# The first group's squared terms taken from the transposed rows, and the tower's first relu moved ahead of the squaring on ScalarE

## The chip, the cores and the metric

The kernel runs on one core of one Trainium2 chip. The metric is the device time of one execution in microseconds. The time before is the median of three executions. All data are 32-bit floats, which TensorE takes in two passes: one matmul of the code is two records in the profile.

## What is computed

2048 rows each look up 32 vectors of 16 numbers, one in each of 32 tables. Three cross layers follow, with H = 64 outputs per coordinate, and then a small tower:

```python
x0 = e                                   # [B=2048, M=32, D=16]
xk = x0
for W in (W0, W1, W2):                   # W0 [32,32,64], W1 and W2 [32,64,64]
    xk = relu(einsum('bmd,bhd,mhk->bkd', x0, xk, W))
    outs.append(sum(xk, axis=2))         # [B, 64]
h = concatenate([*outs, dense_ctx], axis=1)       # [B, 208]
h = relu(h @ W_top1 + b_top1)            # 512
h = relu(h @ W_top2 + b_top2)            # 256
y = h @ W_top3                           # [B, 1]
```

In layer 0 both factors are x0, so the product of fields m and h appears twice and is computed once, with the two weights added. The 32 squares (m = h) have no partner and are a term of their own.

## The kernel before

The 2048 rows are 16 groups (g) of 128. A group's 16 coordinates are 4 chunks of 4 coordinates, 512 columns (coordinate, row) each, and the chunks are two pairs, p = 0 and 1. c is the chunk in the pair.

The five engines run programs of their own, in the order in which they are written out, and meet in counting semaphores:

- **GpSimd (POOL)** issues 32 indirect DMAs for each group, two groups ahead (`look_up`), and makes some product blocks in SBUF (`zp`, three buffers): the four of layer 0 of the next group (`layer0`, L319) and the last block of steps 4g+1, 4g+2 (half of it) and 4g+4 (`last_block`, L332). In groups 14 and 15 `last_block` is whole and also serves step 4g+3.
- **TensorE (PE)** transposes the rows of the next group into the PSUM tile `stage` (L377), contracts product blocks with weights into three PSUM banks of `acc` (`contract`, L443; `layer0`, L401; `squares`, L416), and runs the tower on `stage` (`mlp1` L454 and L455, `mlp2` L464, `mlp3` L471).
- **ScalarE (ACT)** moves the transposed rows to SBUF (`x0_out`, L512), squares them by chunk (`square`, L516), copies each finished layer as relu tiles for the next one (`xk_tiles`, L537 and L543, and L551 for GpSimd's blocks), takes results to `zs` (`take`, L559) and does the relus of the tower (`h1_out` L578, `h2_out` L586).
- **VectorE (DVE)** multiplies x0 with the xk tiles (`products`, L669, blocks of 128x2048), adds the coordinates (`add_coordinates`, L696) and the two chunks of a pair (`add_chunks`, L705, three adds of 64x128 with both inputs in SBUF).
- **SyncE (SP)** issues the loads. The transposed rows go to a scratch in DRAM twice (`x0_copy`), and come back in other orders: `rep` (L221), `x0_b` (row copies, L233, L250, L254) and, by chunk, `sq` (L248 for group 0, L276 for the others).

Each group has four steps s = 4g to 4g+3: layers 1 and 2, for p = 0 and 1. A step's contraction has four parts, j = 0 to 3, of 16 matmul records each.

**The start.** In group 0 VectorE makes the layer 0 blocks (`first_layer0`: L680 in four pieces of 128x1024 for p = 0, L686 for p = 1). The loads are shared between SP's queue and ScalarE's queue (`first_loads`: x0_b rows t = 0 and 2 on ScalarE's, 1 and 3 on SP's). SP issues rep, then `sq`, then rows t = 1 and 3. The order on PE is layer0(0, 0), then squares(0), then step 0. ScalarE makes the first xk tiles when squares(0) is done.

**The tower in a group.** The tower of group g-1 runs inside group g. PE's order is contract(4g+1), mlp1(g-1), contract(4g+2), mlp2(g-1), layer0(g+1, 0), contract(4g+3) with squares(g+1) behind its first part, mlp3(g-1), layer0(g+1, 1). mlp2 waits for `h1_ready`, which `h1_out` sets. layer0(g+1, 0) writes bank 0 of `acc` and waits for xk_tiles(4g+3) and take(g, 1, 1), which read that bank. ScalarE's order in the same stretch is:

```python
xk_tiles(4 * g + 2)
take(g, 1, 0)
if g + 1 < G:
    square(g + 1)          # waits for the load of sq
xk_tiles(4 * g + 3)        # waits slot by slot for VectorE
take(g, 1, 1)
if g > 0:
    h1_out(g - 1)
take(g, 2, 0)
```

Of the kernel before, what the change touches and what calls it, by code (L numbers as in the profile page):

```python
# [13 lines left out]
G = B // P  # L14
# [32 lines left out]
def build(nc, dense_t, ids, tables, w0_a, w0_b, w0_squares, w1, w2, wt1, bt1, wt2, bt2, wt3, out):  # L47
    x0_dram = nc.dram_tensor("x0_scratch", [2, ROWS, PAIRS, 2, N], F32, kind="Internal").ap()
    ctx = ExitStack()
    with ctx:  # L50
# [3 lines left out]
        def sem(name):  # L54
# [14 lines left out]
        w_sq = sb("w_sq", [P, 2, H])  # L69
        w_cin = sb("w_cin", [P, 2, KT, H])  # L70
# [52 lines left out]
            (w0_s, w0_a), (w0_t, w0_b), (w_sq, w0_squares), (w_cin[:, 0], w1), (w_cin[:, 1], w2),  # L123
# [44 lines left out]
        def block_at(b):  # L168

            return z[:, (dve_made[b] - 1) % ZR]  # L170

        def pool_block_at(b):
            return zp[:, (pool_made[b] - 1) % PR]
# [16 lines left out]

        def x0_copy(g, copy):
            return x0_dram[g % 2, M * copy:M * (copy + 1)].rearrange("m pr c n -> (m pr c) n")

        def rep_copy(g, p):

            first = x0_dram[g % 2, 19, p:p + 1]
            src = bass.AP(first.tensor, first.offset, [[ROW, M], [4 * ROW, 4], [1, 2 * N]])
            return rep[:, p].rearrange("p c n -> p (c n)"), src

        def chunk_copy(g):  # L200

            first = x0_dram[g % 2, 0]
            return sq[:], bass.AP(first.tensor, first.offset, [[N, CHUNKS], [ROW, M], [1, N]])

        def row_copy(g, p, i, t):

            at, loads = half_of(g, p, i)
            first = x0_dram[g % 2, T * i + t, p:p + 1]
            src = bass.AP(first.tensor, first.offset, [[ROW, M], [0, 4], [1, 2 * N]])
            return x0_b[:, at, t].rearrange("p c n -> p (c n)"), src  # L210
# [4 lines left out]
        def _(sp):  # L215
# [19 lines left out]
            def load_dense(g):  # L235
                if g >= 2:
                    sp.wait_ge(h1_done, g - 1)
                sp.dma_start(mlp_in[H:H + D, 1 + g % 2], dense_t[g]).then_inc(dense_loaded[g % 2], DMA)

            def first_front():  # L240

                sp.wait_ge(x0_in_sbuf, 1)
                sp.dma_start(x0_copy(0, 0), x0_t[:]).then_inc(x0_stored, DMA)
# [12 lines left out]
            def front(g):  # L256
                sp.wait_ge(x0_in_sbuf, g + 1)
                if g >= 2:

                    sp.wait_ge(x0_by_chunk, DMA * (g - 1))  # L260
# [9 lines left out]
                for copy in range(2):  # L270
                    sp.dma_start(x0_copy(g, copy), x0_t[:]).then_inc(x0_stored, DMA)
# [3 lines left out]
                sp.wait_ge(squares_done, g)  # L275
# [18 lines left out]
        def _(pool):  # L294
            def look_up(g, fields):
# [17 lines left out]
            def layer0(g, p):  # L313
# [54 lines left out]
        def _(pe):  # L368
            def transposes(g):
# [5 lines left out]
                by_coord = looked_up[:, g % 2].rearrange("p (mc q) -> p q mc", q=DC)  # L375
# [415 lines left out]
```

## Time and profile before

| | |
|---|---|
| median of 3 executions | 1221.29 us (1219.85 to 1223.13) |
| the profiled execution's own time | 1223.06 us |
| its span in the profile | 1221.3 us |
| PE busy | 1117.0 us, 91% |
| DVE busy | 1121.7 us, 92% |
| ACT busy | 715.5 us, 59% |
| POOL busy | 954.0 us, 78% |

The time of an execution holds the span and 1.8 us around it. PEld is TensorE's loading of weights, which overlaps its matmuls. SPq and ACTq rows are DMAs that these engines issue, and their duration is that of issuing. Busy time is averaged over the start, the body of groups and the end, which have different limits. An idle time in brackets is that of the engine just before the instruction, with what ended it.

### The profile page before, as it was taken

To read this page: it belongs to the slowest core of one execution; us is meant where nothing else is said; L and a number is where in the kernel's file an instruction comes from. 1 tells how busy PE (TensorE), PEld (TensorE's weight loads), DVE (VectorE), ACT (ScalarE), POOL (GpSimd) and SP (SyncE) were. 2 spreads that over 40 slices of the span, in tenths; PEclk is the share of its full clock that TensorE was granted. 3 is DMA by queue.
4 is the path that set the end of the run, shared out by engine and by line. 5 is a ranking of instruction groups with operands and counts; after the bars stand their busy time and mean duration, and the time that the engine had idled before them with its cause. 6 is when DMAs were issued, how large, how long until landed. Compare 5 with 4: busy or idle time off the path is not lost.

```text
span 1221.3 us, 14708 instructions
## 1 busy us (share of the span) xinstructions
PE 1117.0 (91%) x5376; PEld 411.6 (34%) x5376; DVE 1121.7 (92%) x580; ACT 715.5 (59%) x1249; POOL 954.0 (78%) x626
## 2 busy tenths in 40 slices
PE   0168999999999999999999999999999999999997
PEld 0013334333333333333333333333333333333343
DVE  0069999999999999999999999999999999998991
ACT  0026565765766576665756676576657666575761
POOL 7776887888888888888898888888888888837320
PEclk9989999999999999999999999999999999999998
DMA  3464625364553525464362536455362546436000
GB/s 91 128 219 133 204 68 188 100 202 142 158 187 85 181 97 187 143 192 153 121 201 70 184 117 201 142 156 189 82 195 89 184 143 193 152 117 219 1 1 0
DMA packets 67014, 171.49 MB, mean 140 GB/s; under 512 B 14368, under 2 KB 23344, under 8 KB 66944
## 3 DMA queue, kind: packets, MB, share of 16 engines
q1 hardware_dynamic: 49232, 161.87, 37.4%
q0 software_dynamic: 16384, 4.23, 5.8%
q10 hardware_dynamic: 1328, 4.47, 1.0%
q8 instruction: 43, 0.70, 0.2%
q14 instruction: 27, 0.22, 0.1%
HBM read 162.11 MB, written 8.40 MB: 140 GB/s over the span
## 4 chain that ended last, share of the span: by engine, by line
PE 53%; DVE 25%; ACT 9%; issue 8%; DMA 3%; POOL 2%; SPq 0%; DVEq 0%; ACTq 0%
PE acc L443 38%; DVE z L669 23%; PE acc L401 8%; ACT xk L543 5%; PE stage L464 3%; POOL looked_up L303 2%; ACT zs L559 1%; PE acc L416 1%; DMA sq<-x_scratch 1%; DMA x_b<-x_scratch 1%; ACT h L578 1%; DVE zvec L696 1%; PE stage L377 1%; PE stage L471 1%; ACT xk L537 0%
## 5 line engine op out<-in xcount | busy, mean ns | idle before, releaser
L669 DVE TENSOR_TENSOR z<-x_b,xk 128x2048 f32<-128x2048 f32 (+1 forms) x477 | 1039.3, 2244 | 10.6 <-ACT xk L537 10.4
L443 PE MATMUL acc<-z,w_cin 128*64 128x512 f32 x3764 | 899.1, 595 | 14.9 <-DVE z L669 10.4
L303 POOL DMA_INDIRECT looked_up<-tbl,idx x512 | 489.6, 956 | 148.8 <-issue 144.1
L443 PEld LDWEIGHTS acc<-z,w_cin 128*64 128x64 f32 x3764 | 291.6, 137 | 590.3 <-issue 557.6
L543 ACT ACTIVATE xk<-acc 32x512 f32<-32x512 f32 x512 | 288.8, 564 | 76.4 <-DVE z L669 69.9
L319 POOL TENSOR_TENSOR zp<-x_b,rep 128x2048 f32<-128x2048 f32 x60 | 272.9, 4573 | 15.4 <-PE acc L401 5.2
L537 ACT ACTIVATE xk<-acc 64x512 f32<-64x512 f32 x256 | 145.9, 570 | 209.1 <-PE acc L416 81.5
L332 POOL TENSOR_TENSOR zp<-x_b,xk_pool 128x2048 f32<-128x2048 f32 (+1 forms) x48 | 191.1, 3982 | 70.7 <-ACT xk_pool L551 28.6
L559 ACT ACTIVATE zs<-acc 128x512 f32<-128x512 f32 x96 | 104.8, 1128 | 89.6 <-DVE zvec L696 65.3
L443 PE MATMUL acc<-zp,w_cin 128*64 128x512 f32 x332 | 150.3, 592 | 0.0
L551 ACT ACTIVATE xk_pool<-acc 32x512 f32<-32x512 f32 x192 | 113.2, 590 | 2.9
L401 PE MATMUL acc<-zp,w_s 128*64 128x512 f32 x480 | 109.7, 599 | 0.0
L696 DVE TENSOR_REDUCE zvec<-zs 128x128 f32<-128x1024 f32 x48 | 57.8, 1205 | 11.6 <-ACT zs L559 11.6
L464 PE MATMUL stage<-h,wt_s 128*128 128x128 f32 x256 | 37.6, 307 | 19.1 <-ACT h L578 19.1
L377 PE MATMUL stage<-ident,looked_up 128*128 128x128 f32 x64 | 12.3, 317 | 44.1 <-DMA looked_up<-tbl,idx 44.1
L680 DVE TENSOR_TENSOR z<-x_b,rep 128x1024 f32<-128x1024 f32 x4 | 4.8, 1224 | 51.7 <-DMA x_b<-x_scratch 51.7
L401 PEld LDWEIGHTS acc<-zp,w_s 128*64 128x64 f32 x480 | 32.2, 137 | 57.6 <-issue 56.0
L516 ACT ACTIVATE sq<-sq 128x512 f32<-128x512 f32 x16 | 10.1, 631 | 67.7 <-DMA sq<-x_scratch 67.7
L443 PEld LDWEIGHTS acc<-zp,w_cin 128*64 128x64 f32 x332 | 45.5, 137 | 0.0
L464 PEld LDWEIGHTS stage<-h,wt_s 128*128 128x128 f32 x256 | 34.3, 216 | 32.6 <-ACT h L578 32.6
L512 ACT ACTIVATE x_t<-stage 128x512 f32<-128x512 f32 x16 | 9.7, 605 | 43.9 <-PE stage L377 43.9
L454 PE MATMUL stage<-mlp_in,wt_s 128*128 128x128 f32 x128 | 27.4, 296 | 3.9 <-issue 3.9
(24 smaller groups left out, 201.6 us busy)
## 6 DMA issues: line engine op xcount, KB each, us to landing
x_b<-x_scratch SPq DMA_DIRECT2D x248, 512.0 KB, 7.5
rep<-x_scratch SPq DMA_DIRECT2D x32, 512.0 KB, 8.4
looked_up<-tbl,idx POOLq DMA_INDIRECT x512, 2.4
x_scratch<-x_t SPq DMA_DIRECT2D x31, 256.0 KB, 2.4
x_b<-x_scratch ACTq DMA_DIRECT2D x8, 512.0 KB, 14.7
sq<-x_scratch SPq DMA_DIRECT2D x16, 256.0 KB
w_cin<-w SPq DMA_DIRECT2D x2, 512.0 KB, 4.6
wt_s<-wt SPq DMA_DIRECT2D x1, 512.0 KB, 6.2
```

The source lines that it names most:

```text
L303: pool.indirect_dma_start(out=looked_up[:, g % 2, m * D:(m + 1) * D], out_offset=None, in_=tables[m], in_offset=bass.IndirectOffsetOnAxis( ...
L319: nc.gpsimd.tensor_tensor(pool_block_at((g, p, "l0", c)), x0_b[:, at, :, c], rep[:, p, c].unsqueeze(1).to_broadcast([P, T, N]), ALU.mult,) ...
L332: nc.gpsimd.tensor_tensor(pool_block_at((s, 3, 1))[:, first:T], x0_b[:, at, first:T, 1], xk_pool[:, pool_copy(s) % 2].unsqueeze(1).to_broa ...
L401: last = nc.tensor.matmul(to[H * c:H * (c + 1)], w0_s[:, t], rows_of((g, p, "l0", c), t), start=(p == 0 and t == 0), stop=(p == 1 and t == ...
L443: last = nc.tensor.matmul(to[H * c:H * (c + 1)], w_cin[:, layer - 1, k], rows_of((s, j, c), u), start=(k == 0), stop=(k == KT - 1))
L464: last = nc.tensor.matmul(stage[:, cols], wt2_s[:, k, cols], h1[:, k], start=(k == 0), stop=(k == F1 // P - 1))
L537: last = nc.scalar.activation(xk[first:first + H, c], src[H * c:H * (c + 1)], ACT.Relu)
L543: last = nc.scalar.activation(xk[32 * q:32 * q + 32, 2 + c], src[first:first + 32], ACT.Relu)
L551: last = nc.scalar.activation(xk_pool[32 * q:32 * q + 32, n % 2], src[first:first + 32], ACT.Relu)
L559: nc.scalar.activation(zs[:, :, DC * p:DC * (p + 1)].rearrange("p b q -> p q b"), acc[:, BANK[layer][p]].rearrange("p (q b) -> p q b", q=D ...
L669: nc.vector.tensor_tensor(block_at((s, j, c))[:, 0:last], x0_b[:, at, 0:last, c], xk[:, 2 * arr + c].unsqueeze(1).to_broadcast([P, last, N ...
L696: nc.vector.tensor_reduce(zvec[:, layer], zs[:], AX.X, ALU.add).then_inc(zvec_ready, 1)
```

## The change

Three things change what is executed:

1. **Squares of group 0.** ScalarE squares `stage` straight into `sq` after it has issued its copy of x0_t to DRAM. The chunk load of `sq` is gone for group 0. The squared rows lie as (field, chunk) on 128 partitions, so there are four weight matrices `w_sq_first` of 128x64, one for each chunk, with zeros in the rows of the other chunks. They are one more weight load of 128 KB in SP's queue, with the other weights.
2. **Their matmuls.** In group 0 `layer0(0, p)` begins with two matmuls on `w_sq_first`, and `squares(0)` is gone: its four matmuls of 64 rows, which came last, are four of 128 rows, two ahead of each pair's products. `xk_tiles(0)` then waits for layer0(0, 0), and the counts of `squares_done` and `x0_by_chunk` are one lower throughout.
3. **ScalarE's order.** `h1_out(g - 1)` stands directly behind take(g, 1, 0), ahead of square(g + 1), xk_tiles(4g+3) and take(g, 1, 1).

The rest writes sizes as functions of the group (`SIZES`, `cols(g)`, `FIRST`). `SIZES` is 16 times 128, so all shapes, the number of groups and the addresses inside the tiles are those of before.

```diff
+        w_sq_first = sb("w_sq_first", [P, CHUNKS, H])
...
-            (w0_s, w0_a), (w0_t, w0_b), (w_sq, w0_squares), (w_cin[:, 0], w1), (w_cin[:, 1], w2),
+            (w0_s, w0_a), (w0_t, w0_b), (w_sq, w0_squares), (w_sq_first, w0_squares_first), (w_cin[:, 0], w1), (w_cin[:, 1], w2),
...
                 for p in range(PAIRS):
                     load_rep(0, p)
-                    if p == 0:
-                        sp.dma_start(*chunk_copy(0)).then_inc(x0_by_chunk, DMA)
                     for t in (1, 3):
...
+                if g == 0:
+                    pe.wait_ge(sq_ready, 1)
+                    for c in range(2):
+                        nc.tensor.matmul(
+                            to[H * c:H * (c + 1)], w_sq_first[:, 2 * p + c], sq[:, 0:cols(0)], start=True, stop=False)
                 if g + p > 0:
                     blocks_ready((g, p, "l0", 0), (g, p, "l0", 1))
...
-                            start=(p == 0 and t == 0), stop=(p == 1 and t == T - 1))
+                            start=(g > 0 and p == 0 and t == 0), stop=(t == T - 1 and (g == 0 or p == 1)))
...
             layer0(0, 0)
-            squares(0)
...
             def square(g):
-                act.wait_ge(x0_by_chunk, DMA * (g + 1))
-                nc.scalar.activation(sq[:], sq[:], ACT.Square).then_inc(sq_ready, 1)
+                n = cols(g)
+                if g == 0:
+                    nc.scalar.activation(sq[:, 0:n], stage[:, 0:n], ACT.Square).then_inc(sq_ready, 1)
+                else:
+                    act.wait_ge(x0_by_chunk, DMA * g)
+                    nc.scalar.activation(sq[:, 0:n], sq[:, 0:n], ACT.Square).then_inc(sq_ready, 1)
...
                 take(g, 1, 0)
+                if g > 0:
+                    h1_out(g - 1)
                 if g + 1 < G:
                     square(g + 1)
                 xk_tiles(4 * g + 3)
                 take(g, 1, 1)
-                if g > 0:
-                    h1_out(g - 1)
                 take(g, 2, 0)
...
                 act.wait_ge(x0_in_sbuf, 1)
-                act.dma_start(x0_copy(0, 1), x0_t[:]).then_inc(x0_stored, DMA)
+                act.dma_start(*x0_copy(0, 1)).then_inc(x0_stored, DMA)
+                square(0)
                 act.wait_ge(x0_stored, 2 * DMA)
```

## Rows read from the trace of the kernel before

**Rows 1.** Busy time of each engine, the page's first part.

```profile
PE 1117.0 (91%) x5376; PEld 411.6 (34%) x5376; DVE 1121.7 (92%) x580; ACT 715.5 (59%) x1249; POOL 954.0 (78%) x626
```

**Rows 2.** Sum and mean over ten stretches, one for each group from 135 to 834 us.

```profile
sum 699.00, PE 686.25 PEld 249.49 DVE 698.73 ACT 445.07 POOL 598.21; mean PE 68.62 PEld 24.95 DVE 69.87 ACT 44.51 POOL 59.82
```

**Rows 3.** Timeline of DVE: start us, us, instruction, [idle before <-releaser].

```profile
73.87 8.88 DVE L669 TENSOR_TENSOR z<-x_b,xk 128x2048 f32<-128x2048 f32 x4 [4.76 <-ACT xk L537]
...
598.66 1.34 DVE L705 TENSOR_TENSOR mlp_in<-zvec,zcross 64x128 f32<-64x128 f32 x3
...
1086.69 0.88 DVE L705 TENSOR_TENSOR mlp_in<-zvec,zcross 64x128 f32<-64x128 f32 x3
...
1128.39 15.47 DVE L669 TENSOR_TENSOR z<-x_b,xk 128x2048 f32<-128x2048 f32 x7 [5.60 <-ACT xk L537]
...
1187.86 6.66 DVE L669 TENSOR_TENSOR z<-x_b,xk 128x2048 f32<-128x2048 f32 x3
1206.15 1.22 DVE L696 TENSOR_REDUCE zvec<-zs 128x128 f32<-128x1024 f32 x1 [11.64 <-ACT zs L559]
```

**Rows 4.** Timeline of POOL.

```profile
100.95 4.59 POOL L332 TENSOR_TENSOR zp<-x_b,xk_pool 128x2048 f32<-128x2048 f32 x1 [4.25 <-ACT xk_pool L551]
...
333.06 9.10 POOL L319 TENSOR_TENSOR zp<-x_b,rep 128x2048 f32<-128x2048 f32 x2 [1.13 <-issue]
...
594.65 4.57 POOL L332 TENSOR_TENSOR zp<-x_b,xk_pool 128x2048 f32<-128x2048 f32 x1
...
664.19 4.58 POOL L332 TENSOR_TENSOR zp<-x_b,xk_pool 128x2048 f32<-128x2048 f32 x1
```

**Rows 5.** Timeline of all engines at the start, 49 to 91 us.

```profile
49.38 0.62 SPq L248 DMA_DIRECT2D sq<-x_scratch  x1
...
62.44 0.63 ACT L516 ACTIVATE sq<-sq 128x512 f32<-128x512 f32 x1 [16.61 <-DMA sq<-x_scratch]
...
64.95 2.36 DVE L680 TENSOR_TENSOR z<-x_b,rep 128x1024 f32<-128x1024 f32 x2 [8.75 <-DMA x_b<-x_scratch]
...
66.24 5.30 PE L401 MATMUL acc<-z,w_s 128*64 128x512 f32 x12 [7.91 <-DVE z L680]
...
67.88 1.22 DVE L680 TENSOR_TENSOR z<-x_b,rep 128x1024 f32<-128x1024 f32 x1 [0.56 <-DMA x_b<-x_scratch]
...
71.47 1.09 PE L416 MATMUL acc<-sq,w_sq 64*64 64x512 f32 x8
...
87.30 3.65 PE L401 MATMUL acc<-z,w_s 128*64 128x512 f32 x16 [0.21 <-DVE z L686]
```

**Rows 6.** DMA queue of SP from 56 to 62 us: packets, MB, share.

```profile
q1 hardware_dynamic: 260, 0.86, 46.9%
```

**Rows 7.** Timeline of ACT and PE in group 4, 400 to 419 us.

```profile
400.13 0.39 PE L455 MATMUL stage<-mlp_in,wt_s 80*128 80x128 f32 x2
...
403.69 0.63 ACT L516 ACTIVATE sq<-sq 128x512 f32<-128x512 f32 x1 [2.41 <-DMA sq<-x_scratch]
...
414.25 1.10 ACT L559 ACTIVATE zs<-acc 128x512 f32<-128x512 f32 x1
...
416.30 2.05 PE L464 MATMUL stage<-h,wt_s 128*128 128x128 f32 x16 [1.67 <-ACT h L578]
```

**Rows 8.** Timeline of PE and ACT in groups 14 and 15.

```profile
1112.16 0.59 PE L443 MATMUL acc<-zp,w_cin 128*64 128x512 f32 x1
...
1113.36 1.11 ACT L559 ACTIVATE zs<-acc 128x512 f32<-128x512 f32 x1
...
1115.41 3.46 PE L464 MATMUL stage<-h,wt_s 128*128 128x128 f32 x16 [2.65 <-ACT h L578]
...
1184.39 0.59 PE L443 MATMUL acc<-zp,w_cin 128*64 128x512 f32 x1
...
1187.42 3.68 PE L464 MATMUL stage<-h,wt_s 128*128 128x128 f32 x16 [2.44 <-ACT h L578]
```

**Rows 9.** Stretch after TensorE's idle time: busy us (instructions), PEclk, DMA share, GB/s.

```profile
1116.00:1120.00 4.00, 4.00 (x20) 3.11 (x21) 4.00 (x3) 1.14 (x1) 1.49 (x1) 0.60 0.86 300
```

More of the change, by code:

```diff
@@ L13 @@
 B, M, D, H = 2048, 32, 16, 64
-G = B // P
+SIZES = [P] * (B // P)
+G = len(SIZES)
+FIRST = [sum(SIZES[:g]) for g in range(G)]
 N = 512
@@ L189, in pool_copy, with cols, of_chunk, of_x0 @@
             return COPY_STEPS.index(s) + 1
+        def cols(g):
+            return DC * SIZES[g]
+        def of_chunk(rows, g, c):
+            return rows[..., c * cols(g):(c + 1) * cols(g)]
+        def of_x0(g, first, dims):
+            start = x0_dram[g % 2, first:first + 1]
+            return bass.AP(start.tensor, start.offset, dims)
         def x0_copy(g, copy):
-            return x0_dram[g % 2, M * copy:M * (copy + 1)].rearrange("m pr c n -> (m pr c) n")
+            n = cols(g)
+            return of_x0(g, copy * M * CHUNKS * n, [[n, P], [1, n]]), x0_t[:, 0:n]
         def rep_copy(g, p):
-            first = x0_dram[g % 2, 19, p:p + 1]
-            src = bass.AP(first.tensor, first.offset, [[ROW, M], [4 * ROW, 4], [1, 2 * N]])
-            return rep[:, p].rearrange("p c n -> p (c n)"), src
+            n, row = cols(g), CHUNKS * cols(g)
+            return rep[:, p, 0:2 * n], of_x0(g, 19 * row + 2 * p * n, [[row, M], [4 * row, 4], [1, 2 * n]])
         def chunk_copy(g):
-            first = x0_dram[g % 2, 0]
-            return sq[:], bass.AP(first.tensor, first.offset, [[N, CHUNKS], [ROW, M], [1, N]])
+            n, row = cols(g), CHUNKS * cols(g)
+            return sq[:, 0:n], of_x0(g, 0, [[n, CHUNKS], [row, M], [1, n]])
         def row_copy(g, p, i, t):
+            n, row = cols(g), CHUNKS * cols(g)
             at, loads = half_of(g, p, i)
-            first = x0_dram[g % 2, T * i + t, p:p + 1]
-            src = bass.AP(first.tensor, first.offset, [[ROW, M], [0, 4], [1, 2 * N]])
-            return x0_b[:, at, t].rearrange("p c n -> p (c n)"), src
+            src = of_x0(g, (T * i + t) * row + 2 * p * n, [[row, M], [0, 4], [1, 2 * n]])
+            return x0_b[:, at, t, 0:2 * n], src
         block = ctx.enter_context(nc.Block())
@@ L270, in front @@
                 for copy in range(2):
-                    sp.dma_start(x0_copy(g, copy), x0_t[:]).then_inc(x0_stored, DMA)
+                    sp.dma_start(*x0_copy(g, copy)).then_inc(x0_stored, DMA)
                 sp.wait_ge(x0_stored, 2 * DMA * (g + 1))
@@ L471, in mlp3 @@
                     last = nc.tensor.matmul(
-                        stage[0:1, 0:P], wt3_s[:, k:k + 1], h2[:, k], start=(k == 0), stop=(k == F2 // P - 1))
+                        stage[0:1, 0:r], wt3_s[:, k:k + 1], h2[:, k, 0:r], start=(k == 0), stop=(k == F2 // P - 1))
                 last.then_inc(y_done, 1)
@@ L569, in cross @@
                     other = H - first
-                    last = nc.scalar.activation(zcross[first:first + H, tile], zvec[other:other + H, layer], ACT.Copy)
+                    last = nc.scalar.activation(
+                        zcross[first:first + H, tile, 0:SIZES[g]], zvec[other:other + H, layer, 0:SIZES[g]], ACT.Copy)
                 last.then_inc(zcross_ready, 1)
@@ L592, in y_out @@
                     act.wait_ge(out_stored, DMA * g)
-                nc.scalar.activation(y_s[:], stage[0:1, 0:P], ACT.Copy).then_inc(y_ready, 1)
+                r = SIZES[g]
+                nc.scalar.activation(y_s[:, 0:r], stage[0:1, 0:r], ACT.Copy).then_inc(y_ready, 1)
                 act.wait_ge(y_ready, g + 1)
-                act.dma_start(out[g].rearrange("r one -> one r"), y_s[:]).then_inc(out_stored, DMA)
+                act.dma_start(out[FIRST[g]:FIRST[g] + r].rearrange("r one -> one r"), y_s[:, 0:r]).then_inc(out_stored, DMA)
             def iteration(g):
@@ L637, in _ @@
             first_loads()
-            square(0)
             act.wait_ge(weights_loaded, WEIGHTS)
@@ L756 @@
     of_chunk = (row // M % 2)[:, None] == np.arange(2)
+    square_first = row // CHUNKS
+    of_chunk_first = (row % CHUNKS)[:, None] == np.arange(CHUNKS)
+    by_group = np.zeros((P, G, M), np.int32)
+    for g in range(G):
+        by_group[:SIZES[g], g] = np.asarray(ids)[FIRST[g]:FIRST[g] + SIZES[g]]
     def tiles(w):
```

132 lines of the change are left out of this document (78 added, 54 removed).

## The prediction, made before the changed kernel was seen

> **What bounds the kernel now.** I read the shares of busy time first. Two engines are above 90%, PE and DVE, and POOL is at 78% [rows 1]. That decides nothing, so I cut the body into ten stretches of one group each. PE works 68.62 us of a mean of 69.90, DVE 69.87 [rows 2]: in the body DVE never stands still, and PE has 1.3 us to spare in each group.
>
> The timeline of DVE says whether its busy time is its own. Its first cross product starts at 73.87. After that it is idle at two places of any size, 5.60 us ahead of 1128.39 and 11.64 us ahead of 1206.15 [rows 3]. But the three small adds of L705 take 0.88 us at 1086.69 and 1.34 us at 598.66 [rows 3]. At 598.66 POOL is in the middle of a product that lasts from 594.65 to 599.22 [rows 4], and DVE's adds get through only behind it. So 0.46 us of DVE's time there is a wait for POOL. POOL's product comes again after 69.54 us (664.19 less 594.65) [rows 4], which is the period, and DVE alone would need 69.54 - 0.46 = 69.08. In the body POOL's program is the wall, DVE is 0.5 us behind it, PE 0.9 us. Now and then POOL waits as well, as the 1.13 us ahead of 333.06 for a group's loads [rows 4].
>
> The start is a chain of loads. DVE's second piece waits 8.75 us for row t = 1 and starts at 64.95, the fourth starts at 67.88; PE ends layer0(0, 0) at 66.24 + 5.30 = 71.54 and the squares at 71.47 + 1.09 = 72.56 [rows 5], and DVE's 73.87 hangs on that, with 4.76 us of idle time [rows 3].
>
> The end is another machine. No group is looked up any more, POOL has room, and both idle times of DVE follow a TensorE that stood still for `h1_out`: 2.65 us ahead of 1115.41 and 2.44 us ahead of 1187.42 [rows 8]. The change moves just this relu.
>
> **The change part by part.**
>
> *The squares of group 0, matmuls.* They leave the place behind layer0(0, 0): 72.56 - 71.54 = 1.0 us on the chain. Two of the new matmuls stand ahead of layer0(0, 0), where PE has nothing to do until the first piece of DVE: nothing. The other two stand ahead of layer0(0, 1): 4 records at 3.65 / 16 = 0.23 us are 0.9 us, of which 0.21 us of idle time there [rows 5] hides some, so xk_tiles(1) comes up to 0.7 us later against the rest. DVE has four blocks of 2.2 us to make (8.88 / 4 [rows 3]) before it needs these tiles. I take 0; without that cover it costs 0.7.
>
> *The load of sq.* SP's queue loses 0.262 MB ahead of row t = 1. From 56 to 62 us that queue moved 0.86 MB [rows 6], so 0.143 MB/us, and the load is worth 0.262 / 0.143 = 1.8 us. From below: if ScalarE's queue takes the freed turns, or another row is late next, 0. From above: the load is 128 rows of 2 KB among rows of 4 KB, and counted by packets (260 in 6 us [rows 6]) it is 128 / 43.3 = 3.0 us. I take 1.8, which is how rows 6 price a byte. Behind t = 1 the pieces t = 2 (1.2 us) and t = 3 follow; t = 3 is in the same queue behind the same load and moves by the same. Row t = 2 lies in the other queue and is late next if it had landed just before 64.95. The Trainium skill (DMA: Bandwidth & Descriptors, "Queues, rings and completion order") says that each DMA engine takes turns between the rings, a packet at a time. By it the freed turns belong to SP's own ring while both have work, so 1.8 to 3.0 us and not 0.
>
> *The square itself* now reads `stage`. It costs 0.63 us as the old one [rows 5] and lies in ScalarE's wait for the stores of x0_t to land: 0. The extra weight load of 128 KB lies under the 32 lookups of group 0, long ahead of 49 us: 0.
>
> *Does the start's 2.8 us reach the end?* DVE has no idle time between 73.87 and the end of group 14, so it passes the gain on if POOL moves too. POOL's first product waits 4.25 us for ScalarE's copy of the tiles of step 1 [rows 4]; up to 4.25 us it moves with the others. The loads of group 1 start from ScalarE's x0_out, which moves too. So 2.8 us pass through.
>
> *The relu in the body.* In group 4 mlp1 ends at 400.13 + 0.39 = 400.52 and ScalarE waits for sq until 403.69, 2.41 us of it idle [rows 7]. The four relus (0.95 us, from take's end at 415.35 to mlp2's start at 416.30 [rows 7]) fit in there: 0 for the tiles behind them. PE's wait of 1.67 us goes, since mlp2 no longer waits; layer0(g+1, 0) waits for take(g, 1, 1) at 415.35 and follows at once. PE gets ahead by that and then waits for DVE's blocks instead. POOL's program has nothing in it that comes earlier. I take 0 for the 13 groups of the body. From below 0 too, since nothing comes later; from above the 0.46 us of DVE in each of 13 groups, 6 us, if POOL were not the wall, and some of the waits like the 1.13.
>
> *The relu in group 14.* contract(58) ends at 1112.16 + 0.59 = 1112.75. mlp2 can start there and takes 2.05 us as in group 4 [rows 7], to 1114.80. take(14, 1, 1) ends at 1114.47 [rows 8], so layer0(15, 0) starts at 1114.80. Before it was 1115.41 + 3.46 = 1118.87 [rows 8]: 4.1 us. Of these 1.4 are that mlp2 ran 3.46 us; behind the idle time the granted clock of 1116 to 1120 was 0.60 [rows 9], a mix of its two levels, 1.2 and 2.4 GHz; in group 4 the same records took 2.05 us behind a shorter idle time. squares(15), the tiles of step 60 and DVE's 1128.39 follow. DVE's idle time of 5.60 us [rows 3] covers it all. If the clock still falls, 2.7 are left.
>
> *The relu in group 15.* contract(62) ends at 1184.39 + 0.59 = 1184.98. mlp2 then ends at 1187.03 instead of 1187.42 + 3.68 = 1191.10 [rows 8]: 4.1 us, for contract(63) and all that follows, and on top of group 14's, since PE ends later than DVE here: DVE's last block is ready at 1187.86 + 6.66 = 1194.52 and DVE then waits 11.64 us for PE [rows 3]. DVE's blocks are late next: three quarters of contract(63), 3 x 3.65 us as 16 such records took in rows 5, bring PE from 1187.03 to 1198.0, behind 1194.52. So all 4.1 count; 2.4 if the clock falls.
>
> **The sum.** 1.0 + 1.8 + 4.1 + 4.1 = 11.0 us off a span of 1221.3: 1210.3. The profiled execution took 1223.06, so 1212.1 on its own scale. It stood 1.8 us above the median of 1221.29, from which the sum gives 1210.3. I say 1210.5.
>
> **The rivals.**
>
> - *The body gets faster too.* The wall is DVE's or PE's own work and POOL's is stretched by them. For it: the three periods lie within 1 us. Against it: the adds wait for POOL in the body and not at 1086.69. It gives 1210.5 less 6: 1204.5. Chance 0.10.
> - *The start's gain is lost at the adds.* If POOL doesn't move with DVE (its lookups are counted from time 0), DVE only runs sooner into POOL's product. The 4.25 us speak against it. 1213.3. Chance 0.10. The Trainium skill (SBUF — State Buffer, "SBUF: two separate sides") says that a DVE instruction with two SBUF inputs and a GpSimd one that reads SBUF shut each other out for a whole instruction. By it DVE waits for the whole rest of the product, so a lead over POOL is never kept: this rival, if POOL stands still. The 1.34 against 0.88 us agree with that.
> - *One of the two gains at the end is missing,* as some other wait holds PE at the same place (take(14, 1, 1) is only 0.3 us ahead of the new start). 1214.5. Chance 0.10.
> - *Neither is there.* Only the start: 1218.5. Chance 0.05.
> - *Slower: the relu blocks ScalarE.* h1_out waits for mlp1, and behind it now stand square(g+1), xk_tiles(4g+3) and two takes. mlp1 may come 403.69 - 400.52 - 0.95 = 2.2 us later than in group 4 before the square moves; each us beyond the slack that the tiles have themselves is a us of DVE in 14 groups. One us of it makes 1210.5 + 14 = 1224.5. It decides where PE lags DVE by more than that, and PE lags less with the change, not more. Chance 0.05.
>
> The forecast has 0.60. Its own range is 1208 (3.0 for the load, a wait of POOL gone) to 1213.5 (the clock falls both times). The range 1205 to 1216 takes in most of the first three rivals.
>
> 0.3%, 3.7 us, is about what a measurement of this kernel can tell from no change. Faster: 0.60 + 0.10 + 0.10 + 0.10 is 0.90, less 0.03 for causes not thought of: 0.87. Same 0.08, slower 0.05.
>
> **What would show it.** DVE's first cross product at 71.1 and no idle PE behind layer0(0, 0). The period of POOL's product still 69.5, the adds of L705 still 1.3 to 1.4 us. No wait of PE for L578 in groups 1 to 14, mlp2 2.05 us in groups 14 and 15. DVE's idle time ahead of step 60 1.5 us instead of 5.60, and from DVE's last block to the end of contract(63) 4.1 us less. It would be wrong if ScalarE's wait for mlp1 showed up ahead of L578, if POOL's period moved, or if the x0_b rows came at 64.95 as before.

## The result: 19.0 us faster, and the forecast 7.3 us too high

The changed kernel takes 1203.24 us (median of 4, 1202.39 to 1204.72) against 1222.21 us for the kernel before (median of 4, 1219.85 to 1223.50). The ratio is 0.9855, with a 95% interval of 0.9837 to 0.9874, so the change is clear of the noise. The forecast was 1210.5, with a range down to 1205. The direction was right and the size was not: 19.0 us came where 11 were forecast.

The profiled execution of the changed kernel took 1202.48 us with a span of 1200.7, so 20.6 us of span went. The first part of the page (busy time, share, instructions) tells almost nothing of that. Against [rows 1] each engine has the same count of instructions, and the busy time of PE, DVE, ACT and POOL moves by under 3 us. What went is waiting.

```profile
PE 1114.9 (93%) x5376; PEld 418.6 (35%) x5376; DVE 1119.4 (93%) x580; ACT 718.1 (60%) x1249; POOL 953.4 (79%) x626
```

Where the waiting went is read from DVE's timeline after (start us, us, instruction, idle time before it). L724, L712, L750 and L741 are the old L680, L669, L705 and L696.

```profile
55.07 1.23 DVE L724 TENSOR_TENSOR z<-x_b,rep 128x1024 f32<-128x1024 f32 x1 [41.88 <-DMA x_b<-x_scratch]
58.17 2.52 DVE L724 TENSOR_TENSOR z<-x_b,rep 128x1024 f32<-128x1024 f32 x2 [1.87 <-DMA x_b<-x_scratch]
61.18 1.23 DVE L724 TENSOR_TENSOR z<-x_b,rep 128x1024 f32<-128x1024 f32 x1 [0.49 <-DMA x_b<-x_scratch]
66.06 8.88 DVE L712 TENSOR_TENSOR z<-x_b,xk 128x2048 f32<-128x2048 f32 x4 [3.65 <-ACT xk L574]
...
1113.88 15.47 DVE L712 TENSOR_TENSOR z<-x_b,xk 128x2048 f32<-128x2048 f32 x7 [1.33 <-ACT xk L574]
...
1187.50 1.22 DVE L741 TENSOR_REDUCE zvec<-zs 128x128 f32<-128x1024 f32 x1 [7.51 <-ACT zs L597]
```

Set beside [rows 3], this gives the account of the span:

| stretch | before | after | gain | forecast |
|---|---|---|---|---|
| start, up to DVE's first cross product | 73.87 | 66.06 | 7.8 | 2.8 |
| from there to DVE's idle time in group 14 | to 1122.79 | to 1112.55 | 2.4 | 0 |
| that idle time | 5.60 | 1.33 | 4.3 | 4.1 |
| up to 1206.15 / 1187.50 (wait of 11.64 / 7.51) | | | 4.1 | 4.1 |
| last tower, from there to the end | 15.1 | 13.2 | 2.0 | 0 |

1122.79 is 1128.39 less its 5.60 us of idle time, 1112.55 is 1113.88 less 1.33.

Most of the miss lies in the first row. DVE's second piece of layer 0 starts at 58.17 and not at 64.95 [rows 5]. The load of `sq` had cost 6.8 us, and not 1.8.

What TensorE does with it, in PE's timeline of the changed kernel:

```profile
47.19 1.98 PE L421 MATMUL acc<-sq,w_sq_first 128*64 128x512 f32 x4 [1.82 <-ACT sq L549]
...
59.45 5.31 PE L429 MATMUL acc<-z,w_s 128*64 128x512 f32 x12 [1.12 <-DVE z L724]
...
79.62 1.04 PE L421 MATMUL acc<-sq,w_sq_first 128*64 128x512 f32 x4
...
1101.94 2.05 PE L494 MATMUL stage<-h,wt_s 128*128 128x128 f32 x16
...
1170.40 2.05 PE L494 MATMUL stage<-h,wt_s 128*128 128x128 f32 x16
...
1195.49 2.05 PE L494 MATMUL stage<-h,wt_s 128*128 128x128 f32 x16 [1.23 <-ACT h L617]
```

The first squares start at 47.19, eight microseconds ahead of the first piece. layer0(0, 0) ends at 59.45 + 5.31 = 64.76, and ScalarE's first xk tile starts at 64.88. The second layer of the tower (L494, the old L464) has no wait ahead of it in groups 14 and 15 and takes 2.05 us in both, where [rows 8] had 3.46 and 3.68 us behind waits of 2.65 and 2.44. The group of L494 over the whole kernel says the same for all groups: its one wait is the 1.2 us in the last tower (x | busy, mean ns | idle before it).

```profile
L494 PE MATMUL stage<-h,wt_s 128*128 128x128 f32 x256 | 32.8, 281 | 1.2 <-ACT h L617 1.2
```

POOL, the wall of the body, came along. These are its rows after, to be read against [rows 4]:

```profile
96.42 4.55 POOL L354 TENSOR_TENSOR zp<-x_b,xk_pool 128x2048 f32<-128x2048 f32 x1
...
111.00 9.07 POOL L340 TENSOR_TENSOR zp<-x_b,rep 128x2048 f32<-128x2048 f32 x2
...
584.76 4.58 POOL L354 TENSOR_TENSOR zp<-x_b,xk_pool 128x2048 f32<-128x2048 f32 x1
...
654.32 4.58 POOL L354 TENSOR_TENSOR zp<-x_b,xk_pool 128x2048 f32<-128x2048 f32 x1
```

The period is 654.32 - 584.76 = 69.56 us, as before. The 4.25 us that POOL had waited ahead of 100.95 are gone, and this alone would have let only 4.5 us through (100.95 to 96.42). POOL had a second wait behind it. This row of before is that wait, and it has no wait in the rows above:

```profile
118.36 9.08 POOL L319 TENSOR_TENSOR zp<-x_b,rep 128x2048 f32<-128x2048 f32 x2 [2.94 <-DMA x_b<-x_scratch]
```

From 118.36 to 111.00 are 7.4 us: together the two waits covered nearly the whole gain of the start.

### The profile page after: what moved, and what is told of

It reads as the page before. It is cut to its first block, busy times and chain, and to the rows that moved or that the text cites. A ratio compares the mean times of both kernels' runs of the same rounds, so it can differ in the third digit from the quotient of the medians.

```text
span 1200.7 us, 14707 instructions
## 1 busy us (share of the span) xinstructions
PE 1114.9 (93%) x5376; PEld 418.6 (35%) x5376; DVE 1119.4 (93%) x580; ACT 718.1 (60%) x1249; POOL 953.4 (79%) x626
## 4 chain that ended last, share of the span: by engine, by line
PE 56%; DVE 29%; issue 10%; POOL 2%; ACT 2%; DMA 1%; DVEq 0%; SPq 0%; ACTq 0%
PE acc L470 44%; DVE z L712 27%; PE acc L429 6%; PE stage L494 3%; POOL looked_up L324 2%; DVE zvec L741 2%; PE stage L483 1%; PE acc L443 1%; ACT xk L574 1%; PE stage L484 1%; DMA x_b<-x_scratch 1%; DVE z L731 0%; DMA x_scratch<-x_t 0%; PE stage L400 0%; DMA looked_up<-tbl,idx 0%
## 5 line engine op out<-in xcount | busy, mean ns | idle before, releaser
L712 DVE TENSOR_TENSOR z<-x_b,xk 128x2048 f32<-128x2048 f32 (+1 forms) x477 | 1039.1, 2241 | 5.2 <-ACT xk L574 5.0
L470 PEld LDWEIGHTS acc<-z,w_cin 128*64 128x64 f32 x3764 | 300.2, 138 | 588.8 <-issue 559.6
L354 POOL TENSOR_TENSOR zp<-x_b,xk_pool 128x2048 f32<-128x2048 f32 (+1 forms) x48 | 191.0, 3979 | 66.2 <-ACT xk_pool L588 24.5
L741 DVE TENSOR_REDUCE zvec<-zs 128x128 f32<-128x1024 f32 x48 | 57.7, 1202 | 7.5 <-ACT zs L597 7.5
L724 DVE TENSOR_TENSOR z<-x_b,rep 128x1024 f32<-128x1024 f32 x4 | 4.9, 1225 | 44.3 <-DMA x_b<-x_scratch 44.2
L494 PEld LDWEIGHTS stage<-h,wt_s 128*128 128x128 f32 x256 | 29.8, 191 | 13.7 <-issue 12.2
L494 PE MATMUL stage<-h,wt_s 128*128 128x128 f32 x256 | 32.8, 281 | 1.2 <-ACT h L617 1.2
L400 PEld LDWEIGHTS stage<-ident,looked_up 128*128 128x128 f32 x64 | 9.1, 210 | 57.6 <-issue 57.6
```

The lines of the kernel that those rows point to most:

```text
L354: nc.gpsimd.tensor_tensor(pool_block_at((s, 3, 1))[:, first:T], of_chunk(x0_b[:, at, first:T], s // 4, 1), xk_pool[:, pool_copy(s) % 2, 0: ...
L470: last = nc.tensor.matmul(to[H * c:H * (c + 1)], w_cin[:, layer - 1, k], rows_of((s, j, c), u), start=(k == 0), stop=(k == KT - 1))
L494: last = nc.tensor.matmul(stage[:, i * P:i * P + r], wt2_s[:, k, f], h1[:, k, 0:r], start=(k == 0), stop=(k == F1 // P - 1))
L712: nc.vector.tensor_tensor(block_at((s, j, c))[:, 0:last], of_chunk(x0_b[:, at, 0:last], s // 4, c), xk[:, 2 * arr + c, 0:n].unsqueeze(1).t ...
L741: nc.vector.tensor_reduce(zvec[:, layer, 0:SIZES[g]], zs[:, 0:SIZES[g]], AX.X, ALU.add).then_inc(zvec_ready, 1)
```

## The experiments

All times are medians, with the lowest and the highest; ratios are to runs of the kernel before on the same chip.

### 1 and 2: each half of the change alone

`e1_squares_only` is the changed kernel with ScalarE's order put back:

```diff
-                if g > 0:
-                    h1_out(g - 1)
                 if g + 1 < G:
                     square(g + 1)
                 xk_tiles(4 * g + 3)
                 take(g, 1, 1)
+                if g > 0:
+                    h1_out(g - 1)
```

> The changed kernel with ScalarE's order of before (h1_out behind take(g, 1, 1)); the squares of group 0 stay changed. Theory: the start (7.8 us at DVE's first cross product, 73.87 to 66.06) and the 2.4 us by which the body is shorter both come from the squares, and the relu gives only the end. Then it is 10 us faster than before, near 1212, and the end of it shows TensorE's waits of 2.5 us ahead of the tower's second layer in groups 14 and 15 again. Rival: the body's 2.4 us come from the relu; then 7.8 us faster, near 1214.5, and GpSimd's last product of step 4g+1 in group 9 is 7.8 us, not 9.9 us, ahead of that of before.

Measured: 1213.32 us (1210.28 to 1215.90), ratio 0.9931 (0.9906 to 0.9957), span 1212.9. The second piece comes at 58.15 and the first cross product at 65.38, so the whole gain of the start belongs to the squares. The body is not shorter in this trace: DVE's idle time of group 14 begins 1049.1 us behind that cross product, where the kernel before has 1048.9 and the changed one 1046.5.

```profile
1120.08 15.47 DVE L712 TENSOR_TENSOR z<-x_b,xk 128x2048 f32<-128x2048 f32 x7 [5.62 <-ACT xk L574]
```

The waits of PE at the end are back:

```profile
1107.09 3.30 PE L494 MATMUL stage<-h,wt_s 128*128 128x128 f32 x16 [2.66 <-ACT h L617]
...
1179.12 3.62 PE L494 MATMUL stage<-h,wt_s 128*128 128x128 f32 x16 [2.45 <-ACT h L617]
```

`e2_relu_only` is the kernel before with the two lines of `h1_out` moved as in the change, and nothing else.

> The kernel before with h1_out moved behind take(g, 1, 0), nothing else. Theory: the two waits of TensorE at the end go, 4.1 us each, 8.2 us in all, near 1214; up to 2 us more if TensorE's clock is back at the full level sooner in the last group's tower, as in the changed kernel. GpSimd's period stays 69.5 us. Rival (the relu also makes the body shorter by 2.4 us): near 1211.5.

Measured: 1212.39 us (1211.62 to 1213.86), ratio 0.9925 (0.9901 to 0.9949), span 1212.1. DVE's timeline has the start of before and both gains at the end:

```profile
65.16 2.36 DVE L680 TENSOR_TENSOR z<-x_b,rep 128x1024 f32<-128x1024 f32 x2 [9.22 <-DMA x_b<-x_scratch]
...
74.50 2.29 DVE L669 TENSOR_TENSOR z<-x_b,xk 128x2048 f32<-128x2048 f32 x1 [5.59 <-ACT xk L537]
...
1125.24 15.47 DVE L669 TENSOR_TENSOR z<-x_b,xk 128x2048 f32<-128x2048 f32 x7 [1.32 <-ACT xk L537]
...
1198.86 1.22 DVE L696 TENSOR_REDUCE zvec<-zs 128x128 f32<-128x1024 f32 x1 [7.50 <-ACT zs L559]
```

5.60 - 1.32 = 4.3 and 11.64 - 7.50 = 4.1 us: the relu's two terms, alone. Here the body takes 1049.4 us. So the 2.4 us by which it is shorter in the changed kernel are in neither half's trace, and neither side of the expectation of e1 holds. The two halves add up within the noise: 1221.32 - 1213.32 = 8.0 us for e1 and 1221.32 - 1212.39 = 8.9 us for e2 are 16.9 of the 19.0, and each ratio is uncertain by about 3 us.

### 3 and 4: the same bytes in two patterns

What made the load of `sq` dear? One theory says its bytes or its packets. The other says its pattern. It reads four chunks as [4, 32, 512]. In this theory the length of the slowest dimension decides over how many DMA engines a transfer is spread. Four of the sixteen would get all of it, and be late with their share of every row of x0_b behind it. `e3_chunk_load` puts a load of 256 KB into the changed kernel at the old place, into a tile that nobody reads. `e4_spread_load` reads the same 256 KB as [128, 512].

```diff
                     load_rep(0, p)
+                    if p == 0:
+                        sp.dma_start(spare[:], of_x0(0, 0, [[N, CHUNKS], [ROW, M], [1, N]])).then_inc(spare_loaded, DMA)
                     for t in (1, 3):
```

> The changed kernel with a load of 256 KB in the chunk pattern of before ([4 chunks, 32 fields, 512]) put back behind rep in SyncE's queue, into a tile that nothing reads. Theory A (the load's pattern puts it on few of the 16 DMA engines, which then are late with their part of every row behind it): the second piece of DVE starts near 65 us again instead of 58.17, and the kernel loses 5 to 7 us against the changed one, near 1209. Theory B (the load costs its bytes, as predicted): 1.8 us, near 1205. Theory C (it is the place of the square, not the load, that gave the start): no loss. The Trainium skill (DMA: Bandwidth & Descriptors, 'Why a DMA increments its semaphore by 16 and not by 1') says that the number of engines is the largest one up to 16 that divides the slowest dimension of both sides, here 4; that is theory A.

e4 differs from e3 in one line:

```diff
-                        sp.dma_start(spare[:], of_x0(0, 0, [[N, CHUNKS], [ROW, M], [1, N]])).then_inc(spare_loaded, DMA)
+                        sp.dma_start(spare[:], of_x0(0, 0, [[N, P], [1, N]])).then_inc(spare_loaded, DMA)
```

> As the run with the chunk pattern put back, same place, same 256 KB in pieces of 2 KB, but read as 128 rows one behind the other ([128, 512]) instead of [4, 32, 512]. Theory A (few engines): the loss is only that of bytes or packets, the second piece of DVE starts 1 to 3 us behind 58.17, and the kernel is 1 to 3 us slower than the changed one, near 1205. Rival (pieces of 2 KB or the place in the queue are what costs): the same loss as with the chunk pattern, near 1209.

Measured: e3 1209.77 us (1208.90 to 1210.62), ratio 0.9906 (0.9882 to 0.9930); e4 1205.35 us (1204.75 to 1206.85), ratio 0.9868 (0.9844 to 0.9891). DVE's timeline of e3, with the idle time that the load makes:

```profile
65.86 2.43 DVE L729 TENSOR_TENSOR z<-x_b,rep 128x1024 f32<-128x1024 f32 x2 [9.82 <-DMA x_b<-x_scratch]
```

And of e4:

```profile
58.92 2.36 DVE L729 TENSOR_TENSOR z<-x_b,rep 128x1024 f32<-128x1024 f32 x2 [2.95 <-DMA x_b<-x_scratch]
```

Against 58.17 without a load, and 57.75 in another execution of the changed kernel, the spread load costs 0.8 to 1.2 us and the chunk load 7.7 to 8.1. Bytes, number of pieces (128 of 2 KB), queue and place are the same in both, so 65.86 - 58.92 = 6.9 us belong to the pattern. (The medians are only 4.4 us apart. In these two traces 2.4 us are made up in the body, where DVE's small adds take 20.6 us in e3 and 23.0 in e4. That sum differs between executions, as shown under e5 to e7.) The Trainium skill ("DMA: Bandwidth & Descriptors", section "Why a DMA increments its semaphore by 16 and not by 1", under how many engines) says that the number of engines is the largest up to 16 that divides both slowest dimensions: 4 for e3, 16 for e4. The two runs agree with it.

The windows show how little one sees of this while other loads are under way. From 58 to 60 us both have every engine busy by the DMA share (the last column but one), and yet e4 moves 415 GB/s and e3 297. The second row of each is the end of group 0's loads. First e3:

```profile
58.00:60.00 2.00, 0.07 (x2) 0.00 (x0) 0.00 (x0) 0.00 (x0) 1.39 (x3) 1.00 1.04 297
...
78.00:80.00 2.00, 1.93 (x6) 0.78 (x8) 2.00 (x1) 1.20 (x3) 1.39 (x3) 0.50 0.32 117
```

Then e4:

```profile
58.00:60.00 2.00, 0.00 (x0) 0.00 (x0) 1.08 (x1) 0.00 (x0) 1.39 (x3) 1.00 1.03 415
...
78.00:80.00 2.00, 2.00 (x12) 0.68 (x10) 2.00 (x1) 0.00 (x0) 1.70 (x2) 1.00 0.06 4
```

At the end the averages do tell the two apart. In e3 a remainder runs on at a share near a quarter: 0.32 from 78 to 80, and 0.26 at 98 GB/s from 79 to 80. Four of sixteen would be 0.25. In e4 the share goes from 0.52 (76 to 77) to 0.01 (77 to 78) at once. The kernel before has the same remainder (0.33, then 0.26 at 85 GB/s, from 78 to 80), the changed kernel has none. Which DMA engine a packet ran on, the trace doesn't say, so that it was four of them stays a conclusion from the two runs, this remainder and that rule. One more thing differs: e3 reads its pieces of 2 KB from DRAM in steps of 8 KB, e4 one behind the other. No run separates this, but the rows of x0_b are read in steps of 8 KB too, and come early in e4.

### 8: the chunk load behind the rows

`e8_chunk_load_later` is the kernel before, with the chunk load issued behind the rows instead of ahead of them.

```diff
                     load_rep(0, p)
-                    if p == 0:
-                        sp.dma_start(*chunk_copy(0)).then_inc(x0_by_chunk, DMA)
                     for t in (1, 3):
                         ...
+                    if p == 0:
+                        sp.dma_start(*chunk_copy(0)).then_inc(x0_by_chunk, DMA)
```

> The kernel before with one line moved: group 0's load of sq in chunk order is issued behind rows t = 1 and 3 of p = 0 instead of ahead of them. Theory (few engines carry it, so what is queued behind it is late and not what is ahead): the second piece of DVE starts near 58.5 instead of 64.95, sq is squared near 64 and the squares follow at about 65 to 66, and the kernel gains 4 to 6 us, near 1216.5. Rival (the load costs wherever it is, as it takes its share of the engines): under 2 us.

Measured: 1221.93 us (1219.42 to 1223.83), ratio 1.0010 (0.9997 to 1.0024). The gain that I expected did not come. The rows came early, and `sq` late, as the timelines of DVE and ScalarE show:

```profile
57.97 2.48 DVE L680 TENSOR_TENSOR z<-x_b,rep 128x1024 f32<-128x1024 f32 x2 [2.12 <-DMA x_b<-x_scratch]
...
73.88 2.29 DVE L669 TENSOR_TENSOR z<-x_b,xk 128x2048 f32<-128x2048 f32 x1 [11.95 <-ACT xk L537]
```

```profile
69.91 0.63 ACT L516 ACTIVATE sq<-sq 128x512 f32<-128x512 f32 x1 [24.20 <-DMA sq<-x_scratch]
```

layer0(0, 0) ended at 64.47 (its last group of matmuls is 59.25 + 5.22), and then PE waited 6.12 us for the squares at 70.59. Behind this wait its granted clock was at the lower level (0.50 from 68 to 72 us), and the squares took 1.98 us instead of 1.09 [rows 5]. ScalarE could square 19.4 us after the issue of the load at 50.53. The rows ahead of the load came as early as without it (57.97 against 58.17), and the load itself was late: whatever stands second pays. Both orders were now tried in the kernel before, and neither helps; another pattern (e9), or no load, does.

### 9: another pattern and nothing else

`e9_before_spread` is the kernel before, with all sixteen loads of `sq` as [128, 512] and weights masked by chunk, so that the matmuls of the squares have 128 rows. It still loads `sq` in group 0 and keeps the old order on PE and ScalarE.

```diff
-        w_sq = sb("w_sq", [P, 2, H])
+        w_sq = sb("w_sq", [P, CHUNKS, H])
...
-            return sq[:], bass.AP(first.tensor, first.offset, [[N, CHUNKS], [ROW, M], [1, N]])
+            return sq[:], bass.AP(first.tensor, first.offset, [[N, P], [1, N]])
...
-                        rows = slice(H * p, H * (p + 1))
...
-                            acc[H * c:H * (c + 1), BANK[0][p]], w_sq[rows, c], sq[rows],
+                            acc[H * c:H * (c + 1), BANK[0][p]], w_sq[:, 2 * p + c], sq[:],
```

> The kernel before with its order of work, and only the pattern of the loads of sq changed: 128 rows one behind the other, so 16 DMA engines in place of 4, with masked weights and 4 matmuls of 128 rows in squares(g). Theory: group 0's sq is there before the rows t = 1 and 3, which come near 59, and DVE's first cross product starts near 68 (66 and the squares' 1 to 2 us on the chain) instead of 73.87; 5 to 6 us faster than before, plus up to 2 us of the body's waits for loads: 1213 to 1216. Rival (it was the squares' leaving the chain and not the pattern that gave the start): under 2 us.

Measured: 1212.28 us (1211.54 to 1213.05), ratio 0.9925 (0.9908 to 0.9941). The pattern alone gives 9.8 us on the same chip (before: 1222.12). DVE:

```profile
59.24 2.36 DVE L679 TENSOR_TENSOR z<-x_b,rep 128x1024 f32<-128x1024 f32 x2 [2.95 <-DMA x_b<-x_scratch]
...
68.07 8.88 DVE L668 TENSOR_TENSOR z<-x_b,xk 128x2048 f32<-128x2048 f32 x4 [4.93 <-ACT xk L536]
```

`sq` was squared at 55.95, before the second piece, and the eight matmul records behind layer0(0, 0) take 1.94 us there. Of the 7.8 us of the start, 73.87 - 68.07 = 5.8 are the pattern. The other 2.0 (68.07 to 66.06) are almost all the squares' matmuls, which end at 66.79, 1.8 us behind layer0(0, 0). That layer ends at 65.02 in e9 and at 64.76 in the changed kernel, though its rows come 1.1 us sooner there. The other 4 of the 9.8 us lie behind the start: the body is 4.6 us shorter than in the trace of the kernel before, and POOL's waits for a group's loads went (below).

### 5, 6 and 7: the loads in the body

The chunk load comes again in each group, fifteen times. Do these loads cost anything in the body? `e5_no_chunk_loads` squares the transposed rows in every group, as the change does in the first. `e6_all_spread` keeps the loads in the spread pattern. `e7_changed_again` is the changed kernel without an edit, beside them.

```diff
-                sp.dma_start(*chunk_copy(g)).then_inc(x0_by_chunk, DMA)
...
-                            acc[H * c:H * (c + 1), BANK[0][p], 0:cols(g)], w_sq[rows, c], sq[rows, 0:cols(g)],
+                            acc[H * c:H * (c + 1), BANK[0][p], 0:cols(g)], w_sq_first[:, 2 * p + c], sq[:, 0:cols(g)],
...
-                    act.wait_ge(x0_by_chunk, DMA * g)
-                    nc.scalar.activation(sq[:, 0:n], sq[:, 0:n], ACT.Square).then_inc(sq_ready, 1)
+                    act.wait_ge(x0_in_sbuf, g + 1)
+                    nc.scalar.activation(sq[:, 0:n], x0_t[:, 0:n], ACT.Square).then_inc(sq_ready, 1)
```

> The changed kernel carried on: in every group ScalarE squares x0_t (the transposed rows in SBUF) at the place where it squared the loaded chunks, and squares(g) uses the masked weights, 4 matmuls of 128 rows; the 15 loads of sq in chunk order are gone. Theory (GpSimd sets the body's period of 69.5 us, TensorE has 1 us to spare in a group, and only the waits of 0.5 to 1 us for a group's loads can go): 0 to 2 us faster than the changed kernel, 1201 to 1203. Rival 1 (TensorE needs 0.7 us more in each group and sets the period): 5 to 8 us slower. Rival 2 (the loads on few engines also hold back the body, as at the start): 5 us or more faster, below 1198.

e6 has the matmuls of e5, keeps the loads, and changes their pattern:

```diff
-            return sq[:, 0:n], of_x0(g, 0, [[n, CHUNKS], [row, M], [1, n]])
+            return sq[:, 0:n], of_x0(g, 0, [[n, P], [1, n]])
```

> As the run without chunk loads, but the 15 loads stay and read 128 rows one behind the other, so on all 16 DMA engines. Theory as there: equal to the run without the loads within 1.5 us, since what is left of them is hidden. Rival: bytes of the loads matter in the body; then 2 us or more slower than without them.

> The changed kernel itself, for comparison on the same chip: 1203.2, ratio 0.985. The last group's second tower layer takes 2.05 or 3.78 us from one execution to another, if the level of TensorE's clock there is a matter of chance.

Measured: e5 1201.56 us (1200.67 to 1202.93), e6 1201.92 us (1200.65 to 1203.21), the changed kernel again 1203.35 us (1202.89 to 1206.53). The ratios are 0.9847 (0.9828 to 0.9866), 0.9852 (0.9829 to 0.9875) and 0.9867 (0.9847 to 0.9888). By the medians e5 and e6 are 1.8 and 1.4 us better than the changed kernel; the intervals overlap, so this is a lean and not a proof. The waits are clearer. This is the group of POOL's layer-0 products in the kernel before, its idle time with what ended it; "issue" is a wait that nothing in the profile explains:

```profile
L319 POOL TENSOR_TENSOR zp<-x_b,rep 128x2048 f32<-128x2048 f32 x60 | 272.9, 4573 | 15.4 <-PE acc L401 5.2 <-issue 4.4 <-DMA x_b<-x_scratch 2.9
```

After the change:

```profile
L340 POOL TENSOR_TENSOR zp<-x_b,rep 128x2048 f32<-128x2048 f32 x60 | 273.0, 4575 | 6.0 <-issue 2.3 <-PE acc L470 1.9 <-PE acc L429 1.4
```

In e5:

```profile
L333 POOL TENSOR_TENSOR zp<-x_b,rep 128x2048 f32<-128x2048 f32 x60 | 272.9, 4573 | 3.5 <-PE acc L462 1.8 <-PE acc L422 1.4
```

In the timeline of POOL this part stands ahead of the first product on a new group's rows, here in the changed kernel:

```profile
253.61 9.11 POOL L340 TENSOR_TENSOR zp<-x_b,rep 128x2048 f32<-128x2048 f32 x2 [0.84 <-issue]
```

It is 4.4, 2.3, 4.7, 4.9, 1.1, 3.0, 3.1 and 0.8 us in before, after, e1, e2, e3, e4, e7 and e8, all with chunk loads in the body. It is 0 in e5, which has no such loads, and 0 and 0.2 us in e6 and e9, which have them in the spread pattern. (e10, below, has chunk loads and 13.1 us; there POOL has less to do and waits more.) So these waits come from the pattern of the loads, and how much they cost varies from one execution to the next.

DVE has no idle time in the body, so what POOL loses reaches the time through DVE's small adds, which wait for POOL's products. In all twelve traces the body is 1024.6 us plus the sum of these adds, within 0.1 us. That sum is 24.3 us in before, 24.5 and 24.8 in e1 and e2, 21.9 and 21.8 in the changed kernel and e7, and 19.7 to 19.8 in e5, e6 and e9. But e8, whose body is that of the kernel before, has 21.1. The 2.4 us of the body in the account above are this difference: they lie inside the spread between executions of one body, and no run shows them as a gain of the change.

e5 also shows what it costs PE to contract the squares by 128 rows everywhere: 120 records of 598 ns on PE, 29.1 us busy in place of 16.3. PE is then busy for 692.6 of the 695 us from 135 on, against 683.9 in e7, and the kernel is no slower, as PE had that room.

### 10: is POOL's program the wall?

`e10_fewer_lookups` is the changed kernel with 28 of the 32 lookups from group 2 on. It leaves four fields of those groups ungathered, and is there for its time alone.

```diff
+                    if g >= 2 and m % 8 == 7:
+                        continue
...
-                pe.wait_ge(rows_looked_up[g % 2], M * DMA * (g // 2 + 1))
+                pe.wait_ge(rows_looked_up[g % 2], DMA * (M + (M - 4) * (g // 2)))
```

> The changed kernel with 28 instead of 32 lookups in each group from group 2 on: four fields keep old rows, so this leaves out part of the gathering. It gives GpSimd 5 us of room in each group. Theory (GpSimd's program sets the period at 69.5, DVE is right behind it at 69.1): DVE's three small adds take 0.9 us instead of 1.4, the period is 69.1 and the waits of the body for loads stay or go: 4 to 8 us faster than the changed kernel, 1195 to 1199. Rival 1 (DVE's own work sets the period already): no gain. Rival 2 (GpSimd alone is the wall): up to 5 us in each of 12 groups, 60 us.

Measured: 1194.80 us (1194.05 to 1195.61), ratio 0.9779 (0.9763 to 0.9795). Four lookups at 0.94 + 0.30 us are 5 us of POOL in each of 14 groups, 70 us, and the kernel got only 8.4 us faster than the changed one (1203.24 - 1194.80), a little more than the 4 to 8 expected. DVE's adds no longer wait:

```profile
584.63 0.87 DVE L752 TENSOR_TENSOR mlp_in<-zvec,zcross 64x128 f32<-64x128 f32 x3
...
653.67 0.88 DVE L752 TENSOR_TENSOR mlp_in<-zvec,zcross 64x128 f32<-64x128 f32 x3
```

The period is 653.67 - 584.63 = 69.04 us. The adds cost 14.0 us in the whole kernel, where the changed one has 21.9; the 7.9 us are all that the body gained. POOL was the wall by half a microsecond in each group, and right behind it stands DVE's own work of 69.04, which the prediction had worked out as 69.08.

## Why the prediction was wrong

**The step that failed is "the load of sq".** I priced it by its share of the bytes that SP's queue moves, 0.262 / 0.143 = 1.8 us, with 3.0 us by packets as the upper bound [rows 6]. It was 6.8 us (64.95 to 58.17), 5.0 more than the term. Both prices assume that all DMA engines share in every transfer. For a load of [4, 32, 512] that doesn't hold: e3 and e4 show 65.86 against 58.92 with equal bytes, equal pieces and an equal place, and a remainder at about a quarter of the engines. I read the pattern in the code as a count of pieces of 2 KB, and not by its slowest dimension. The upper bound was therefore no bound, and the range stopped at 1205. With 6.8 in place of 1.8 the sum is 16.0 us, which from 1221.29 gives 1205.3; that is 2.1 us above the measured time.

The Trainium skill's rule on turns between rings (DMA: Bandwidth & Descriptors, "Queues, rings and completion order"), which the prediction weighed at this term, gave 1.8 to 3.0 us by it. The 6.8 us lie outside of that. What sets e3 and e4 apart is the pattern of the load; the queues and what is in them are the same.

**The squares' matmuls, 1.0 us: as forecast.** layer0(0, 0) ends at 64.76 and the first tile starts 0.12 us later. The four records ahead of layer0(0, 1) take 1.04 us and are hidden.

**"The 2.8 us pass through": right, and for more than I had claimed.** 7.8 us of the start reached group 14, because POOL had a second wait (2.94 us ahead of 118.36) behind the one of 4.25. The prediction measured only the first; of the loads of group 1 it said that they move too, and they did. Had the second wait not gone too, POOL would have moved by 4.5 us, and 7.8 - 4.5 = 3.3 us of the start's gain would have been lost against its products; that is argued, not tried. The prediction's reason carried 4.25 us; that all 7.8 passed was luck.

**The relu in the body, 0: right in its mechanism.** PE's waits for L578 are gone in all groups, POOL's period is 69.56, the adds still take 1.39 to 1.43 us in groups 8 and 9. e2 has the relu moved and no gain ahead of group 14. The rival with a faster body (1204.5) came near the measured time for another reason: the body did not become DVE's own work, e10 shows that POOL still held it. That it came near is luck. The 2.4 us that the body gave in the trace are of the size by which it differs between executions (21.1 to 24.3 us of adds for the body of the kernel before). My term allowed for "some of the waits" and took none.

**The relu in groups 14 and 15, 4.1 us each: right.** 4.3 and 4.1 us in the trace, both also in e2, and mlp2 took 2.05 us in both groups, so the clock didn't fall there. The idle time ahead of step 60 is 1.33 us; I had said 1.5.

**The last tower, not in the sum: 2.0 us of the profiled execution.** mlp2(15) took 2.05 us and not 3.78. Nothing in the change does this: the same kernel has 3.78 in e7, and of the twelve traces here only that of the changed kernel and that of e2 have 2.05 (the others 3.74 to 3.78).

**The other rivals.** Of the rivals with a lower gain none came: the start's gain was not lost at the adds, neither gain at the end was missing, and ScalarE wasn't blocked: `h1_out` waits for nothing that comes late, as ScalarE's timeline of group 4 shows. The relu lies inside the time in which ScalarE waits for `sq` anyway.

```profile
391.38 1.14 ACT L617 ACTIVATE h<-stage,bt_s 128x128 f32<-128x128 f32 x4
394.96 0.63 ACT L552 ACTIVATE sq<-sq 128x512 f32<-128x512 f32 x1 [2.44 <-DMA sq<-x_scratch]
```

**What stays open.** The chunk pattern of the loads goes with the "issue" waits of POOL, but why these are 4.9 us in one execution and 0.8 in another was not tried. e5 and e6 are the best versions found, and their lead of 1.4 to 1.8 us over the changed kernel is no larger than the spread of one median.

## What to carry to other kernels

Before a transfer is priced by its bytes, read its access pattern: here the one with a short slowest dimension delayed the wide ones issued behind it, and was late itself when it was issued behind them. A forecast of a gain at the start has to be followed through every wait of the engine that sets the pace, one after the other, and not only through the first. A wait that sits in the shadow of another engine in the body can be the bound in the last groups, where that engine has run out of work: the same edit was worth 0 in 13 groups and 4 us in each of the last two.

## What the runs showed of the hardware

- A load of 256 KB whose slowest dimension is 4 delayed the rows behind it by 7.7 to 8.1 us (e3: 65.86, changed kernel: 58.17 and 57.75); with 128 as the slowest dimension it was 0.8 to 1.2 us (e4: 58.92). Issued behind two rows it took 19.4 us to land (e8).
- While wide loads are under way, the share of busy DMA engines is no measure of that: 1.04 at 297 GB/s and 1.03 at 415 GB/s in the same 2 us. When they are done it is: 0.26 at 98 GB/s in e3 from 79 to 80 us, where e4 had 0.12 at 8 GB/s.
- The clock of TensorE in the last tower differs between executions of one kernel. PE stood still for 3.86 us ahead of this tower in the changed kernel, 3.85 us in e7. The windows of the changed kernel (us, busy time of each engine, granted clock, DMA share, GB/s) show a mix of the two levels, 1.2 and 2.4 GHz: 0.58 over the first layer, 0.88 over the stretch in which the second one starts:

```profile
1190.50:1193.50 3.00, 2.78 (x14) 2.81 (x15) 0.12 (x1) 0.00 (x0) 0.00 (x0) 0.58 0.00 0
1193.50:1197.00 3.50, 2.27 (x17) 1.97 (x17) 0.00 (x0) 1.14 (x4) 0.00 (x0) 0.88 0.00 0
```

  In the kernel before, the same stretch of the second layer is at the lower level throughout, and the 16 records take 3.78 us:

```profile
1213.20:1218.20 5.00, 3.78 (x16) 3.49 (x16) 0.00 (x0) 1.13 (x5) 0.00 (x0) 0.50 0.00 0
```

- DVE's three small adds (both inputs in SBUF) took 0.87 us where POOL had no product under way (e10) and 1.39 to 1.43 us where it had one (changed kernel).
